# A new order for projections, selections and early maxima, and another engine for the eviction of the values

### What is the reference?

```
x = x + 0.5 * ffn(layernorm(x))
x = x + attention(layernorm(x))
x = x + 0.5 * ffn(layernorm(x))

attention:
  cq  = gelu(x @ wq + bq);    q_c = cq @ wqc + bqc;     q_r = x @ wqr + bqr
  ckv = gelu(x @ wkv + bkv);  k_c = ckv @ wkc + bkc;    k_r = x @ wkr + bkr
  v   = ckv @ wv + bv                       # 16 heads of 16
  q_r, k_r = rope(q_r), rope(k_r)
  q = gelu(concat(q_c, q_r)); k = gelu(concat(k_c, k_r))
  out = softmax(causal(q @ k.T / 4)) @ v;   return out @ wo + bo
```

### What was edited?

1. `block_steps` is written anew. It keeps a clock for each engine and a price for each step. At each turn it collects the next possible step of each kind (cc, rot, plain, v, sel, a pair of max) with the time at which its inputs and banks are ready, and takes the one that can begin first, with a rank among those that can begin at once: max first if VectorE is nearly free, then plain, cc, rot, sel, v, and last max if it isn't. rope is put in as soon as its sum is ready by the clocks and the selections of z = 1 of the round before are in the list. m_fold 0 comes behind the last maximum of group 0, m_turn 0 at the very end of the list.
2. Early maxima have three banks (3, 6, 7). Selections and v share three (2, 4, 5), in turn in the order of the list; each entry carries its bank and the step that used it before, and TensorE waits for the reader of that (`ring_read`).
3. The bias of the values is a 65th row of `wv_s`, against a row of ones in `ccT`, so the matmul adds it. The eviction of v is a copy by ScalarE in place of an addition by VectorE. One load of the bias less; one memset of the row of ones by VectorE at the program's start.

```diff
-SHARED_EARLY = (3, 7)
-STACK_BANKS = (4, 5, 6)
+SHARED_EARLY = (3, 6, 7)
+RING_BANKS = (2, 4, 5)
-V_BANK = 2
...
+    order, waiting, ropes = [], [], []
+    free = {"pe": 0.0, "act": 0.0, "dve": 0.0, "pool": 0.0}
+    done = {}
+    ring, early = [], []
+    folded = False
+
+    def run(engine, name, ready, cost):
+        free[engine] = done[name] = max(free[engine], ready + 0.15) + cost
+
+    def give_ropes(until):
+        while ropes and done["added", ropes[0]] <= until and (ropes[0] == 0 or ("sel", ropes[0] - 1, 1, 3) in done):
+            r = ropes.pop(0)
+            order.append(("rope", r))
+            run("act", ("h1", r), done["added", r], 1.25)
+            run("pool", ("l1", r), done["h1", r], 1.3)
+
+    def ring_free():
+        return done[ring[-len(RING_BANKS)]] if len(ring) >= len(RING_BANKS) else 0.0
+
+    def candidates():
+        found = []
+        for r in range(ROUNDS):
+            if ("cc", r) not in done:
+                if r == 0 or ("gelp", r - 1) in done and (r < 3 or ("v", r - 2, 1) in done):
+                    found.append((done["gelp", r - 1] if r else 0.0, 2, ("cc", r)))
+                break
+        for r in range(ROUNDS):
+            if ("rot", r) not in done:
+                if r == 0 or ("h1", r - 1) in done:
+                    found.append((max(done["by", r - 1], done["h1", r - 1] - 2.5) if r else 0.0, 3, ("rot", r)))
+                break
+        for r in range(ROUNDS):
+            if ("plain", r) not in done:
+                if ("ccT", r) in done and (r == 0 or ("sel", r - 1, 0, 3) in done) and (r < 2 or ("v", r - 1, 1) in done):
+                    found.append((done["ccT", r], 1, ("plain", r)))
+                break
+        for r in range(1, ROUNDS):
+            left = [h for h in range(2) if ("v", r, h) not in done]
+            if left:
+                if ("ccT", r) in done:
+                    found.append((max(done["ccT", r], ring_free()), 5, ("v", r, left[0])))
+                break
+        for r in range(ROUNDS):
+            left = [(z, p) for z in range(2) for p in range(4) if ("sel", r, z, p) not in done]
+            if left:
+                z, p = left[0]
+                if (f"l{z}", r) in done:
+                    found.append((max(done[f"l{z}", r], ring_free()), 4, ("sel", r, z, p)))
+                break
         for entry in waiting:
...
+            g, c, a, p = entry
+            built = done["evac", c + 1, g * PAIRS + p]
+            two = early[-len(SHARED_EARLY) + 1] if len(early) >= len(SHARED_EARLY) - 1 else 0.0
+            found.append((max(built, two), 0 if free["dve"] < free["pe"] + 0.5 else 6, ("max", entry)))
+            break
+        return found
+
+    while True:
+        give_ropes(max(free["act"], free["pe"]))
+        found = candidates()
...
+        ready, _, step = min(found, key=lambda e: (max(e[0] + 0.15, free["pe"]), e[1]))
+        if step[0] == "max":
+            g, c, a, p = step[1]
+            waiting.remove(step[1])
+            order.extend([("max", g, 2 * p + e, a, c) for e in range(2)])
+            run("pe", step, ready, 0.45)
+            for e in range(2):
+                run("dve", ("read", step, e), done[step], 0.64)
+                early.append(done["read", step, e])
...
+        run("pe", step, ready, {"cc": 1.9, "rot": 1.9, "plain": 0.95, "v": 0.87, "sel": 0.5}[kind])
+        ended = done[step]
+        if kind == "cc":
+            run("act", ("ccT", r), ended, 0.7)
+        elif kind == "plain":
+            run("act", ("gelp", r), ended, 0.7)
+            run("act", ("h0", r), done["gelp", r], 0.62)
+            run("pool", ("l0", r), done["h0", r], 1.3)
+        elif kind == "rot":
+            run("dve", ("by", r), ended, 2.25)
+            run("pool", ("added", r), done["by", r], 1.3)
+            ropes.append(r)
+        elif kind == "v":
+            run("act", ("vg", *step[1:]), ended, 0.64)
+            ring.append(("vg", *step[1:]))
+        elif kind == "sel":
...
+            run("act", ("evac", r, ga), ended, 0.64)
+            ring.append(("evac", r, ga))
...
+    order.append(("m_turn", 0))
...
-            wv_s = sbe("wv_s", [DC, E])
-            bv_s = sbe("bv_s", [P, E])
+            wv_s = sbe("wv_s", [DC + 1, E])
...
-            ccT = sbe("ccT", [DC, 2, BLK])
+            ccT = sbe("ccT", [DC + 1, 2, BLK])
...
+                elif e[0] == "v":
+                    _, r, h, bank, _ = e
+                    t = TPB * (r - 1) + 2 * h
+                    act.wait_ge(bs["v_mm"], 2 * (r - 1) + h + 1)
+                    act.copy(vg[:, t:t + 2, :, 0:HD], psum[:, bank, :].rearrange("p (t h w) -> p t h w", t=2, h=H)).then_inc(bs["v"], 1)
...
+            dve.memset(ccT[DC:DC + 1, :, :], 1.0).then_inc(s_ones, 1)
...
-                elif e[0] == "v":
-                    _, r, h = e
-                    t = TPB * (r - 1) + 2 * h
-                    dve.wait_ge(bs["v_mm"], 2 * (r - 1) + h + 1)
-                    dve.tensor_tensor(vg[:, t:t + 2, :, 0:HD], psum[:, V_BANK, :].rearrange("p (t h w) -> p t h w", t=2, h=H),
-                                      bv_s[:, :].rearrange("p (h w) -> p h w", h=H).unsqueeze(1).to_broadcast([P, 2, H, HD]),
-                                      ALU.add).then_inc(bs["v"], 1)
```

More of the change, by code:

```diff
@@ L94, in block_steps @@
 def block_steps():
-    order, waiting = [("cc", 0), ("rot", 0)], []
-    stacks = 0
-    def stack(r, z, p):
-        nonlocal stacks
-        order.append(("sel", r, z, p))
-        stacks += 1
-        ga, c = 4 * z + p, r - 1
-        if r:
-            waiting.extend((ga // PAIRS, c, a, ga % PAIRS, stacks) for a in range(c, QT))
-            waiting.sort()
-    def pair(g_most=G):
-        for entry in waiting:
-            g, c, a, p, built = entry
-            if built + 2 <= stacks and g < g_most:
-                waiting.remove(entry)
-                order.extend([("max", g, 2 * p + e, a, c) for e in range(2)])
-                return True
-        return False
@@ L119, in block_steps @@
-    for r in range(ROUNDS):
-        more = r + 1 < ROUNDS
-        order.append(("plain", r))
-        if r:
-            order.append(("v", r, 0))
-        if more:
-            order.append(("cc", r + 1))
-            if r == 0:
-                order.extend([("rope", 0), ("rot", 1)])
-            else:
-                pair()
-        for p in range(4):
-            stack(r, 0, p)
-            if r and p % 2:
-                pair()
-        if r:
-            order.append(("v", r, 1))
-            if more:
-                order.append(("rot", r + 1))
-            else:
-                while pair(1):
-                    pass
-                order.append(("m_fold", 0))
-        for p in range(4):
-            stack(r, 1, p)
-            if r and p % 2:
-                pair()
-            if not more and p == 2:
-                order.append(("m_turn", 0))
-        if more:
-            order.append(("rope", r + 1))
@@ new lines, in block_steps @@
+    if not folded:
+        order.append(("m_fold", 0))
+        for g, c, a, p in waiting[:2]:
+            order.extend([("max", g, 2 * p + e, a, c) for e in range(2)])
+    order.append(("m_turn", 0))
+    rings, used, before = [], 0, {}
+    for e in order:
+        if e[0] in ("sel", "v"):
+            bank = RING_BANKS[used % len(RING_BANKS)]
+            rings.append((*e, bank, before.get(bank)))
+            before[bank] = e
+            used += 1
+        else:
+            rings.append(e)
@@ L523, in count_stacked, with ring_read @@
             return STACKS * r + ga + 1
-        def stack_bank(r, ga):
-            return STACK_BANKS[(STACKS * r + ga) % len(STACK_BANKS)]
+        def ring_read(eng, step):
+            if step and step[0] == "v":
+                eng.wait_ge(bs["v"], 2 * (step[1] - 1) + step[2] + 1)
+            elif step:
+                eng.wait_ge(bs["stacked"], count_stacked(step[1], 4 * step[2] + step[3]))
         def spread_bank(n):
@@ L803, in _ @@
                 elif e[0] == "sel":
-                    _, r, z, p = e
+                    _, r, z, p, bank, _ = e
                     ga = 4 * z + p
@@ L807, in _ @@
                     if r:
[L808 removed]
+                        act.activation(ks[:, ga, (r - 1) * BLK:r * BLK], psum[:, bank, :], ACT.Identity, bias=ones_row[:, :]
                                        ).then_inc(bs["stacked"], 1)
                     else:
[L811 removed]
+                        act.copy(qs[:, ga, :], psum[:, bank, :]).then_inc(bs["stacked"], 1)
             act.activation(warm[:, :], eps_s[:, 0:1], ACT.Exp).then_inc(s_warm, 1)
@@ L1051, in _ @@
                         pe.wait_ge(ff["owned"], 2)
-                    after(pe, bs["stacked"], count_stacked(r, ga) - len(STACK_BANKS))
+                    ring_read(pe, last_step)
                     for low in range(2):
-                        last = pe.matmul(psum[:, stack_bank(r, ga), :], select[:, int(r > 0), low, p, :], part[:, z, low, :],
```

(1 more changed line is left out.)

43 lines of the change are left out of this document (29 added, 14 removed).

### What did one profiled run look like?

One profiled execution on the slowest core, in us unless ns is written; L12 is line 12 of the kernel. 1 busy time (PEld: TensorE's weight loads), 2 busy tenths in 40 slices (PEclk: granted clock), 3 DMA queues, 4 the chain that ended last, 5 costly groups with the idle time before them and its releaser, 6 DMA issues.

```text
span 310.0 us, 4906 instructions; the slowest of 8 cores (300.2 to 310.0 us)
## 1 busy us (share of the span) xinstructions
PE 263.3 (85%) x1733; PEld 153.1 (49%) x1733; DVE 199.7 (64%) x521; ACT 140.1 (45%) x222; POOL 51.8 (17%) x99
## 2 busy tenths in 40 slices
PE   0386489697998989797999999998999899989995
PEld 0354258472544544353464544554455445656673
DVE  1838979574237575738697999998997002436774
ACT  1374300202866464630555657555757887512200
POOL 2640653304633140400000000000000000001000
PEclk9996559899999988955658999999999999979999
DMA  6598600000401000000000000000000000000000
GB/s 161 148 285 187 187 0 0 3 3 4 134 2 68 2 0 0 0 0 3 1 1 3 0 4 1 2 0 4 2 0 3 4 0 3 2 0 0 19 17 33
DMA packets 7739, 9.98 MB, mean 32 GB/s; under 512 B 1464, under 2 KB 5824, under 8 KB 7712
## 3 DMA queue, kind: packets, MB, share of 16 engines
q1 hardware_dynamic: 7616, 9.37, 10.6%
q0 software_dynamic: 96, 0.26, 0.4%
HBM read 9.04 MB, written 0.52 MB: 31 GB/s over the span
## 4 chain that ended last, share of the span: by engine, by line
PE 61%; DVE 16%; issue 8%; DMA 6%; ACT 5%; POOL 3%; SPq 0%; DVEq 0%; ACTq 0%; POOLq 0%
PE psum L1004 12%; PE psum L1112 9%; PE psum L1180 7%; PE psum L1090 5%; PE psum L1054 5%; DVE pmax L1416 4%; PE psum L1026 3%; DMA xs<-x_dram 3%; PE psum L952 3%; PE psum L959 2%; DVE unread_max L1419 2%; PE psum L1033 2%; PE psum L1043 2%; DMA gx<-x_dram,idx 2%; POOL part L682 2%
## 5 line engine op out<-in xcount | busy, mean ns | idle before, releaser
L821 ACT ACTIVATE prob<-psum 128x1024 f32<-128x1024 f32 (+15 forms) x86 | 70.2, 847 | 40.8 <-PE psum L1100 40.2
L1004 PE MATMUL psum<-ks,qs 64*128 64x512 f32 x160 | 65.5, 535 | 9.4 <-DVE pmax L1416 4.8
L1416 DVE TENSOR_REDUCE pmax<-psum 128x1 f32<-128x512 f32 x96 | 61.3, 684 | 13.0 <-PE psum L1004 12.8
L1419 DVE CUSTOM_DVE_ANT_0 unread_max<-psum,mask_q 128x512 f32<-128x512 f32 x64 | 41.5, 686 | 14.3 <-PE psum L1004 14.3
L1004 PEld LDWEIGHTS psum<-ks,qs 64*128 64x128 f32 x160 | 26.9, 207 | 38.4 <-issue 30.5
L1090 PE MATMUL psum<-qs,ks 64*128 64x192 f32 (+15 forms) x256 | 42.3, 340 | 1.8 <-DMA qs<-mrow 0.9
L1112 PE MATMUL psum<-prob,vg 128*17 128x512 f32 (+15 forms) x512 | 38.4, 403 | 0.0
L808 ACT ACTIVATE ks<-psum,ones_row 128x512 fp32r<-128x512 f32 x32 | 20.6, 686 | 28.6 <-PE psum L1054 28.5
L1090 PEld LDWEIGHTS psum<-qs,ks 64*128 64x128 f32 x256 | 27.3, 196 | 12.6 <-ACT prob L821 7.2
L1054 PE MATMUL psum<-part,select 128*128 128x512 f32 x80 | 27.9, 480 | 2.0 <-POOL part L682 1.9
L1180 PE MATMUL psum<-wet_r,ks 128*128 128x512 f32 x96 | 26.2, 420 | 0.0
(11 more groups left out here) (178 smaller groups left out, 348.5 us busy)
## 6 DMA issues: line engine op xcount, KB each, us to landing
trig<-trig_dram SPq DMA_DIRECT2D x5, 512.0 KB, 3.4
xs<-x_dram SPq DMA_DIRECT2D x4, 512.0 KB, 8.1
wet_s<-wet_dram SPq DMA_DIRECT2D x4, 512.0 KB, 9.9
x_own<-x_dram SPq DMA_DIRECT2D x4, 128.0 KB, 6.5
out<-x_own SPq DMA_DIRECT2D x4, 128.0 KB, 1.7
wr_s<-wr_dram SPq DMA_DIRECT2D x1, 256.0 KB, 7.8
mask_q<-mask_q_dram SPq DMA_DIRECT2D x1, 256.0 KB, 7.4
wo_s<-wo_dram SPq DMA_DIRECT2D x1, 256.0 KB, 7.4
```

The lines of the kernel that those rows point to most:

```text
L821: act.activation(prob[:, n % NPB, 2 * p:2 * p + 2, c0:Q], psum[:, 2 * p:2 * p + 2, c0:Q], ACT.Exp, scale=SCALE).then_inc(c_exp, 1)
L1004: pe.matmul(psum[:, slot.bank, :], qs[rows, ga, a * P:(a + 1) * P], ks[rows, ga, c * BLK:(c + 1) * BLK], start=True, stop=True).then_inc(c ...
L1416: dve.reduce_max(best, psum[:, slot.bank, :], AX_X).then_inc(c_read, 1)
L1419: dve.tensor_tensor_reduce(out=unread_max[:, slot.n % 2, :], in0=psum[:, slot.bank, :], in1=mask_q[:, :], scale=1.0, scalar=LOWEST, op0=AL ...
```

### What were the times without the change?

| | |
|---|---|
| median of 3 runs | 311.32 us (310.98 to 311.74) |
| the profiled execution | 311.82 us; its slowest core spans 310.0 us |
| TensorE (matmul) busy | 263.3 us, 85% of the span |
| VectorE busy | 199.7 us, 64% |
| ScalarE busy | 140.1 us, 45% |
| GpSimd busy | 51.8 us, 17% |
| block stage, first cc to first scores | 70.73 to 156.33 us |

### What was predicted before the run?

TensorE's sequence was taken to set the pace, with holes and halved clock. First scores at 141.6 us (136.8 + 4.2 + 0.6), plus attention's 153.7, gave 295.3; with 1.8 around the span 297.1 us, range 291 to 305.

### Faster or slower?

The edit saved 4.4% of the run time.

The changed kernel takes 297.75 us in the median of four runs (296.95 to 298.32), the kernel before 311.53 (310.98 to 311.87) in the same batch: ratio 0.956 [0.953, 0.9585]. The forecast was 297.1. Its profiled execution took 297.62 us, 2.1 more than the span of its slowest core. In some executions of any variant the cores of one die show a lower clock and the time is some per cent longer; all times and ratios here leave these out.

A forecast was written before the change was run, and what follows sets the result against it.

The forecast's parts named there:

- rival A: The forecast itself: full clock throughout the block stage, whole 294 to 300 us; chance 0.55.
- B: Rival: clock falls again in the block stage despite smaller holes; both falls cost 10.6 us, giving 307.7; chance 0.20.
- B's small case: One small or late clock fall in the block stage: whole 299 to 303 us.
- TensorE's work and holes up to the turned maxima, 66.1 us: Block stage to the turned maxima's end: 63.2 us of work plus 2.9 of holes, ending at 136.8, not 152.1.
- rows do not count: 0: Values' matmuls in the block stage: 65 rows instead of 64 cost 0 us, judged by prices of rot and v.
- rival D: Taller v: weight loads could not run under the matmul before, so 6.6 us would show, 303.7 us; chance 0.02.
- Pause to the first scores, 4.2 + 0.6: From turned maxima to first scores: 4.2 us as before, plus 0.6 as VectorE may have a maximum ahead of its copy.
- Copies of v on ScalarE, 0.686 us each, hidden: Block stage: eight ScalarE copies replace VectorE additions, bounds 0.5 and 1.0 us each, hidden by TensorE; 5.5 us uncovered.
- Three banks remove the holes of 0.80: Block stage: with new banks no selection is late, so the 0.80 us waits at round ends go.
- The attention stage, 153.7 us, between -0.5 and +0.5: First scores to the end: unchanged at 153.7 us, since hardly any maxima move out of attention; slow beginning kept.
- 21 or 22: Pairs of maxima begun early in the block stage under the new order, against 22 before.
- the same order give or take a pair: Attention stage: its order was taken as unchanged but for a pair, so its time stays 153.7 us.

The follow-up runs named there:

- e5: Kernel before, with two projections nobody reads put behind the first v of round 4, where TensorE waited for GpSimd: 307.3 us, ratio 0.988.
- e2: Changed kernel with the block stage's old order of steps; banks, ring, bias row and ScalarE's copies kept: 307.43 us, ratio 0.990.
- e10: Changed kernel with its values' part undone: 64 rows, bias added by VectorE; order and banks kept: 298.89 us, ratio 0.966.
- e9: Changed kernel with values' matmuls over 64 rows, bias left out, ScalarE's copies kept: 296.95 us, ratio 0.956.
- e11: Changed kernel plus a pair of group 1, measured planner prices, unread matmuls ahead of attention, 64-row values with VectorE adding the bias: 294.62 us, ratio 0.950.
- e12: Changed kernel plus a group 1 pair, measured prices, unread matmuls ahead of attention, 64-row values copied by ScalarE, bias through wo into bo: 289.03 us, ratio 0.928.
- e3: Changed kernel in its own order, with only two banks (3 and 7) for early maxima: 304.03 us, ratio 0.979.
- e1: Changed kernel with one more pair of maxima (group 1) right behind the turned maxima of group 0: 294.01 us, ratio 0.945.
- e6: Kernel of e1 plus eight matmuls nobody reads among the six maxima that open attention: 291.7 us, ratio 0.939.
- e4: Changed kernel with values copied out of PSUM by VectorE instead of ScalarE, bias row kept: 298.71 us, ratio 0.961.
- e7: Kernel of e1 with the planner's prices set from the traces, so 25 early pairs, not 22: 291.25 us, ratio 0.937.

### Why was the prediction right, and where it was not?

- **Full clock in the block stage** (rival A against B): right on six cores of the execution traced. Cores 2 and 3 had a fall of 1.5 us, B's small case. e5 shows the cause that the forecast named, the wait in round 4; e2, where the wait is back and the fall with it, shows it from the other side.
- **TensorE's work and holes up to the turned maxima, 66.1 us.** Found: 64.8 (64.2 to their start, 0.60 of them), 66.3 on cores 2 and 3. Of the 2.9 us of holes 0.78 and 0.65 were there; round 4's 0.9 for ScalarE and most of the 1.2 for small ones were not. The turned maxima took 0.60 and not 0.85, and there was one pair fewer than the 22 reckoned.
- **"rows do not count: 0"**: wrong, 1.4 us. I compared the price of v alone with that of rot alone; what the row costs lies between the steps. Part of it shows in the old order too: from plain to v it is 0.96 us in the kernel before and 1.05 in e2, from a pair to v 0.34 and 0.43 (core 1 of both), so some 0.1 us for each half of v. The new order sets pairs behind v as well, and with 65 rows they do not begin inside it. No run has 64 rows in the old order with all else of the change, so how the 1.4 us split is an estimate. Of rival D only the direction held; its 6.6 us was far off.
- **Pause to the first scores, 4.2 + 0.6.** Found 3.65 (137.81 less 134.16, core 3): VectorE's copy did not queue for long. What stood behind the turned maxima before was one selection of two matmuls and a pair, where the prediction counts two selections.
- **Copies of v on ScalarE, 0.686 us each, hidden.** 0.585, hidden. What they free on VectorE I put at nothing; e10 against e9 shows 1.9 us, and e11 against e12, in a tighter order, 3.7 to 5.4.
- **Three banks remove the holes of 0.80.** Right: without the third bank the stage is 4.3 us longer (e3).
- **The attention stage, 153.7 us, between -0.5 and +0.5.** This is the step that failed: 117.3 against 114.7 to the last product with the values on six cores, 120.0 on the slowest; from the first scores to the end 157.7 (295.5 less 137.81) against 153.7. "21 or 22" pairs was walked rightly, but "the same order give or take a pair" was not: the one pair decides when each later group is folded and turned. TensorE's waits for the DMAs of turned maxima went from 0.9 to 3.6 us, the longest 1.8, and one pair put back removed them (e1). The term of 0.5 us had only the pair's own matmuls in it.
- **The total.** The misses cancel. The block stage came 2.4 us under its 70.9 on six cores (1.0 on the slowest). From the first scores to the end the slowest core was 4.0 over: 5.2 more in attention, 1.2 less in the last ffn, whose clock did not fall this time. And its first cc came at 67.9 us, not 70.7: the parts ahead of the stage, which nothing of the change touches but a load and a memset, ended between 65.7 and 69.9 on the cores of this execution. That 297.1 was met within 0.7 us is partly luck.

### What carries over to other kernels?

A moved step is worth more than its own time on an engine: a pair of 0.43 us decided when three later groups were ready, and cost 2.6 us where it was missing. So after a new order look at each thing that a count decides (here the unit at which a group's fold comes), since the next stage is planned from what is left over. Give a planner measured prices: small changes of them found three more pairs to begin early. And ask of a matmul of 64 rows what stands beside it before a row is added; a constant term can often go where it costs nothing.

### What did the hardware show that was not expected?

- The granted clock falls behind some short waits of TensorE and not behind others. In one and the same place of round 4 it fell behind 0.65 us on two cores of the changed kernel, four of e1, three of e6 and none of e9; behind 0.82 on none of e4; behind 0.88 on all eight of e3; behind 1.08 on all eight of e10. The length of the wait alone does not decide: ahead of the first cc TensorE stands idle for 1.5 to 2.2 us in every trace here, and on 111 of the 112 cores that cc ran at full speed (1.90 us; 3.58 on core 4 of e7). A fall cost 1.5 us in the changed kernel and 1.8 in the cc of e11.
- Eight matmuls that nobody reads, in a pause of 4.1 us that was there anyway, took 2.1 us off the next stage (e6, 114.5 to 112.4) and made the pause 0.3 us longer.
- ScalarE's copy of 128x512 fp32 out of PSUM takes 0.585 us where its activation with a bias takes 0.686; VectorE takes 0.686 for a copy (e4) and 0.684 for an addition (e10).
